# Turning the row maxima ahead of the weighted sum in a self-attention on one Trainium2 core

## The chip, the core and the metric

The kernel runs on one core of a Trainium2 chip. The metric is device time in microseconds (us) of one execution; lower is better. TensorE (PE in the rows; PEld is its weight load) multiplies matrices, VectorE is DVE, ScalarE is ACT, GpSimd is POOL, and SyncE (SP) issues the transfers. Each has its own instruction stream, and the streams wait for one another by semaphores written out by hand.

## The reference, cut to what matters

The reference is one decoder layer over x of shape 4 x 512 x 128: x plus self-attention, plus cross-attention on a context of 77 rows, plus a mixture of eight experts, each on a layer norm of x. The change touches the self-attention alone:

```
xq, xk, xv = x @ wq.T, x @ wk.T, x @ wv.T        # each (4, 512, 1024)
reshape(4, 16, 512, 64)                          # rows of 1024 cut into 16 pieces of 64
p = softmax(xq @ xk.T / 8)                       # 512 x 512 for each of 64 (batch, head)
out = (p @ xv).reshape(4, 512, 1024) @ wo
```

Because the reshape does not transpose, one head is 32 tokens (GT) times 16 pieces (C) of 64 numbers: 512 positions (POS) that attend to one another. The kernel calls such a head a group; there are 64.

## The kernel before, in words

The 2048 tokens are cut into 8 parts of 256 tokens; a part has 8 groups, and a group has 4 steps (KB = 4), so a part has 32 steps, counted by k. Parts 0 and 7 are written out, parts 1 to 6 are a hardware loop of three rounds of two parts.

For a group, the kernel makes the 512 x 512 scores twice. `scores` makes them with queries on the partitions, 128 x 512 a step, so that VectorE can take each row's maximum (`maximum`, L426, which writes the negated maximum into `neg_max`). `scores_t_of` makes them transposed, keys on the partitions, in two matmuls: L604 (keys times queries), and L608, which adds the low halves and, through the rows of ones in `keys_ones` and a row of `q_lo`, the negated maximum. ScalarE then takes the exponential (L365) without any further shift. For L608 the maxima must stand in one row along the free axis. So after the four maxima of a group TensorE multiplies `neg_max` by an identity (`turn_maxima`, L573; "the turn" below) into a part of the output bank `ov`, and ScalarE copies that result in four pieces of 1 x 128 into the row of `q_lo` (`max_row`, L384; "the row copy").

`weighted` (L584, sixteen recorded matmuls) multiplies the exponentials by the values, `totals` (L591, four) multiplies their sum over the four steps, which GpSimd has made, by ones. VectorE then divides (`divide_first`, `divide_last`: L454 to L465).

The steps run staggered. In step k TensorE makes the transposed scores of step k + 3 (LAG_ST), the plain scores of step k + 9 (LAG_SM); in every fourth step of a group it also does the weighted sum and totals of that group g and the turn of group g + 2. Last comes a job of the next part, if the step has one (`JOBS`): the transposes at k = 1, the output projection of the part before at k = 2, eight query-key projections at k = 4, 6, ... 18 (so two in each of groups 1 to 4), four value projections at k = 20, 24, 28, 31 (groups 5 to 7). In this text a query-key group is one of groups 1 to 4 of parts 0 to 6, a value group one of groups 5 to 7 of those. VectorE takes the maximum of step k + 9 in step k, divides the group before around it in a group's first step, and after the maximum of an odd step subtracts what a query-key projection of the step before needs (`rest`, L441 and L442, four instructions). ScalarE evacuates the projections (`evacuate`).

The scores bank `sc` has two halves: `scores` of step m waits for the maxima up to m - 2. The four maxima that a turn in step k = 3 (mod 4) needs end with the maximum of step k + 8, whose scores TensorE made one step before, in the group's third step; VectorE takes that maximum in its own third step.

The bank `ov` has two halves too: group g uses half g mod 2, and the turn of g + 2 goes into the other one, whose group g - 1 must have been divided (`attn_ready`). `weighted` waits until the row copy of group g + 1 has left its half (`max_rows_ready`).

Of the kernel before, what the change touches and what calls it, by code (L numbers as in the profile page):

```python
# [23 lines left out]
HG = 8  # L24
PT = HG * GT
PARTS = B * S // PT
KB = POS // P
# [25 lines left out]
def wait_for(eng, sem, count):  # L53

    if not (isinstance(count, int) and count <= 0):
        eng.wait_ge(sem, count)
# [45 lines left out]
def root(act, work, root_wanted, root_ready, tiles=slice(0, NT), turn=1):  # L102

    act.wait_ge(root_wanted, turn)
    act.activation(work[:, 2, tiles], work[:, 0, tiles], ACT.Sqrt).then_inc(root_ready, 1)
# [10 lines left out]
def statistics(dve, chain, x, stats, moments, rstd, work, root_wanted, root_ready):  # L116
# [18 lines left out]


START = [("s", 0), ("s", 1), ("s", 2), ("s", 3), ("v", 0), ("turn", 0), ("s", 4), ("v", 1), ("s", 5), ("st", 0),
         ("s", 6), ("st", 1), ("v", 2), ("s", 7), ("s", 8), ("v", 3), ("st", 2), ("turn", 1)]


def jobs_of(has_before, has_next):

    return {s: j for s, j in JOBS.items() if (has_before if j[0] == "wo" else has_next)}


def jobs_before(part):

    return (part + 1) * len(FIRST_JOBS)
# [10 lines left out]
def self_attention(nc, sb, psum, sem, t):  # L159
# [34 lines left out]
    st = psum("scoresT", [P, 2, POS], F32)  # L194
# [32 lines left out]
    def bank_of(job, part):  # L227

        kind, i = job
        if kind == "qk" and isinstance(part, int) and part < 0:  # L230
            return (pj, ov)[i // 2 % 2][:, i % 2, :]
        return pj[:, ORDER.index(job) % 2, :]
# [9 lines left out]
    def for_parts(eng, steps):  # L242

        steps(0, 0, False, True)
        with eng.Fori(0, (PARTS - 2) // 2) as r:
            steps(r * 2 + 1, 1, True, True)
            steps(r * 2 + 2, 0, True, True)
        steps(PARTS - 1, (PARTS - 1) % 2, True, False)

    with nc.Block() as block:  # L250
# [89 lines left out]
        @block.scalar  # L340
        def _(act):
            root(act, work, root_wanted, root_ready)
            act.wait_ge(w_loaded, 48)
            for w, cs in WEIGHT_PIECES:
                act.activation(w_hi[:, w, cs], w_raw[:, w, cs], ACT.Copy).then_inc(w_hi_ready, 1)

            def evacuate(job, slot, part):
                (kind, i), bank = job, bank_of(job, part)
                if kind == "xt":
                    act.activation(xT_hi[:], bank[:, 0:PT], ACT.Copy).then_inc(xT_hi_ready, 1)  # L350
                elif kind == "qk":
                    made = bank.rearrange("p (w g t) -> p w g t", w=2, g=HG)
                    for h, own in enumerate(halves):
                        last = act.activation(qk[slot][own, :, :, h * PAIRS + i, :], made[own], ACT.Copy)  # L354
                    last.then_inc(hi_ready, 1)
                elif kind == "v":
                    wait_for(act, ov_full, part * HG + 2 * i + 2 if not isinstance(part, int) or part >= 0 else 0)
                    act.activation(vals[:, 2 * i:2 * i + 2, :, :], bank.rearrange("p (g b d) -> p g b d", g=2, b=KB),
                                   ACT.Copy).then_inc(v_ready, 1)

            def exponentials(m, ml, g):

                act.wait_ge(st_full, m + 1)
                wait_for(act, ov_full, g - 1)
                act.activation(probs[:, ml % PB, :], st[:, ml % 2, :], ACT.Exp, scale=DH ** -0.5).then_inc(p_ready, 1)  # L365

            def steps(part, slot, has_before, has_next):
                jobs = jobs_of(has_before, has_next)
                for k in range(STEPS):
                    if k % KB == 0 and (k > 0 or has_before) and (has_next or k // KB + 1 < HG):  # L370
                        max_row(part * HG + k // KB + 1, k // KB + 1, slot)
                    if has_next or k + LAG_ST < STEPS:
                        ahead = k + LAG_ST
                        exponentials(part * STEPS + ahead, ahead, part * HG + ahead // KB)
                    if k in jobs and jobs[k][0] != "wo":
                        act.wait_ge(job_full, jobs_before(part) + FIRST_JOBS.index(jobs[k]) + 1)
                        evacuate(jobs[k], 1 - slot, part)

            def max_row(g, gl, slot):

                act.wait_ge(max_turned, g + 1)
                row = q_lo[slot if gl < HG else 1 - slot][DH:DH + 1, gl % HG].rearrange("p c t -> p (c t)")
                for b in range(KB):
                    last = act.activation(row[:, b * P:(b + 1) * P], ov[GT * b:GT * b + 1, (gl + 1) % 2, 0:P], ACT.Copy)  # L384
                last.then_inc(max_rows_ready, 1)

            def first(job):
                act.wait_ge(job_full, FIRST_JOBS.index(job) + 1)
                evacuate(job, 0, -1)

            for job in FIRST_JOBS:
                if job[0] != "v":
                    first(job)
            act.activation(ident_r[:], ident[:], ACT.Copy).then_inc(ident_ready, 1)
            act.wait_ge(ones_ready, 5)
            for kind, i in START:
                if kind == "v":
                    first((kind, i))
                elif kind == "turn":
                    max_row(i, i, 0)  # L400
                elif kind == "st":
                    exponentials(i, i, i // KB)
            for_parts(act, steps)
            root(act, t["work2"], root_wanted, root_ready, EARLY_TILES, 2)

# [110 lines left out]
        def _(pe):  # L516
# [52 lines left out]
            def turn_maxima(g, gl):  # L569

                pe.wait_ge(max_ready, (g + 1) * KB)
                wait_for(pe, attn_ready, g - 2)
                pe.matmul(ov[:, (gl + 1) % 2, 0:P], neg_max[:, gl % 4, :], ident_r[:], start=True, stop=True).then_inc(max_turned, 1)  # L573
# [21 lines left out]
            def scores_t_of(part, k, slot):  # L595

                b = k % KB
                g_of = k // KB % HG
                s = slot if k < STEPS else 1 - slot
                flat = lambda w: qk[s][:, w, g_of].rearrange("p c t -> p (c t)")  # L600
                keys = flat(1)[:, b * P:(b + 1) * P]
                out = st[:, k % 2, :]
                wait_for(pe, p_ready, part * STEPS + k - 1)
                pe.matmul(out, keys, flat(0), start=True, stop=False)  # L604
                if b == 0:
                    pe.wait_ge(max_rows_ready, part * HG + k // KB + 1)
                    pe.wait_ge(keys_ones_ready, (part * HG + k // KB + 1) * 32)
                pe.matmul(out, keys_ones[:, k // KB % 2, b * P:(b + 1) * P],  # L608
                          q_lo[s][:, g_of].rearrange("p c t -> p (c t)"), start=False, stop=True).then_inc(st_full, 1)

            def steps(part, slot, has_before, has_next):
                jobs = jobs_of(has_before, has_next)
                for k in range(STEPS):
                    if has_next or k + LAG_ST < STEPS:
                        scores_t_of(part, k + LAG_ST, slot)
                    if has_next or k + LAG_SM < STEPS:
                        ahead = k + LAG_SM
                        if ahead == STEPS:
                            pe.wait_ge(qk_ready, (part + 2) * PAIRS)
                        scores(part * STEPS + ahead, ahead, slot if ahead < STEPS else 1 - slot)  # L620
                    gl = k // KB
                    if k % (2 * KB) == KB - 1:
                        pe.wait_ge(v_ready, part * (HG // 2) + gl // 2 + 1)
                    if k % KB == KB - 1:
                        weighted(part * HG + gl, gl, 0, has_next)
                        weighted(part * HG + gl, gl, 1, has_next)
                        totals(part * HG + gl, gl)
                        if has_next or gl + 2 < HG:
                            turn_maxima(part * HG + gl + 2, gl + 2)
                    if k in jobs:  # L630
                        job = jobs[k]
                        project(job, part - 1 if job[0] == "wo" else part + 1,
                                freed(*job_before(job, part, jobs.values())), part)
# [849 lines left out]
```

## Time and profile before

| | us |
|---|---|
| median of 3 runs | 875.86 (874.23 to 876.32) |
| time of the profiled execution | 872.87 |
| span in its trace | 871.1 |
| TensorE busy in the span | 797.6 |
| VectorE busy | 595.4 |
| ScalarE busy | 448.9 |
| GpSimd busy | 361.5 |

The span runs from the first to the last instruction. A busy share counts the recorded length of instructions; matmuls overlap in the records, so the distance between the starts of two matmuls says more than their length. Self-attention takes the span from about 13 to 520 us; cross-attention and the experts follow.

### The profile page before, as it was taken

Reading aid. Unit: us, or ns where it says so; the run is one execution under the profiler, and the core shown is the slowest. Engines: PE = TensorE matmul, PEld = TensorE weight load, DVE = VectorE, ACT = ScalarE, POOL = GpSimd, SP = SyncE. Lnnn points to the kernel's source line nnn. Section 1 sums busy time; section 2 is a strip of 40 time slices with the busy share of each in tenths; the row PEclk is TensorE's granted clock in tenths of the full one; section 3 lists DMA queues with packets and bytes.
Section 4 is the critical chain, followed back from the end, with each engine's and each line's share of the span. In section 5 each row is a group of like instructions: output and inputs, shape, how many; then the busy total and the mean of one; then the engine's idle time right before and its main releaser. Section 6 shows DMA issues by size and latency. Waiting matters only on the chain. (4 is left out here: it accounts for less than half of the span.)

```text
span 871.1 us, 15683 instructions
## 1 busy us (share of the span) xinstructions
PE 797.6 (92%) x4884; PEld 575.5 (66%) x4884; DVE 595.4 (68%) x1388; ACT 448.9 (52%) x927; POOL 361.5 (41%) x300
## 2 busy tenths in 40 slices
PE   3499999999899998999999996899996789999998
PEld 3266576676675765765766555575664678888887
DVE  5679678597497695796785756568675765555554
ACT  3377567476476575575674644244554522332221
POOL 5055545455355455455454556167764220000000
PEclk9699999999999999999999995799999579999999
DMA  4110201202102102002012029100000000000000
GB/s 148 33 46 19 69 13 38 49 19 50 34 22 55 29 20 69 18 22 68 14 37 50 21 53 228 52 1 0 1 1 0 1 0 2 12 0 12 0 12 12
DMA packets 38209, 29.01 MB, mean 33 GB/s; under 512 B 13536, under 2 KB 37344, under 8 KB 38000
## 3 DMA queue, kind: packets, MB, share of 16 engines
q1 hardware_dynamic: 38128, 28.03, 12.6%
q8 instruction: 39, 0.64, 0.3%
q14 instruction: 42, 0.34, 0.1%
HBM read 10.19 MB, written 1.05 MB: 13 GB/s over the span
## 5 line engine op out<-in xcount | busy, mean ns | idle before, releaser
L323 POOL TENSOR_TENSOR p_sum<-p_sum,probs 128x512 f32<-128x512 f32 x128 | 164.1, 1282 | 182.3 <-ACT probs L365 179.1
L426 DVE TENSOR_REDUCE neg_max<-scores 128x1 fp32r<-128x512 f32 x256 | 171.8, 684 | 38.6 <-PE scores L566 35.8
L365 ACT ACTIVATE probs<-scoresT 128x512 f32<-128x512 f32 x256 | 149.6, 597 | 40.8 <-PE scoresT L608 31.2
L584 PE MATMUL out_and_sum<-probs,vals_self 128*64 128x256 f32 x1024 | 124.6, 385 | 0.0
L384 ACT ACTIVATE q_lo<-out_and_sum 1x128 fp32r<-1x128 f32 x256 | 68.4, 267 | 109.0 <-PE out_and_sum L573 101.7
L604 PE MATMUL scoresT<-qk 128*128 128x512 f32 x256 | 113.8, 445 | 5.7 <-issue 5.5
L566 PE MATMUL scores<-qk 128*128 128x512 f32 x256 | 104.2, 409 | 8.8 <-DMA qk<-qk 8.4
L608 PE MATMUL scoresT<-q_lo,keys_ones 128*128 128x512 f32 x256 | 103.4, 404 | 6.9 <-ACT q_lo L384 6.0
L320 POOL TENSOR_TENSOR p_sum<-probs 128x512 f32<-128x512 f32 x64 | 81.7, 1276 | 67.5 <-ACT probs L365 66.6
L1239 ACT ACTIVATE gate<-g 128x512 f32<-128x512 f32 x72 | 42.9, 597 | 119.3 <-PE u L1360 119.3
L1314 DVE TENSOR_TENSOR hidden<-gate,u 128x512 f32<-128x512 f32 x72 | 49.3, 687 | 77.7 <-ACT gate L1239 77.4
L584 PEld LDWEIGHTS out_and_sum<-probs,vals_self 128*64 128x64 f32 x1024 | 67.8, 136 | 49.2 <-issue 16.7
L1371 PEld LDWEIGHTS y<-down,hidden 128*128 128x128 f32 x576 | 75.7, 195 | 8.9 <-issue 3.7
L1371 PE MATMUL y<-down,hidden 128*128 128x128 f32 x576 | 76.2, 278 | 3.2 <-DVE hidden L1314 3.2
L846 POOL TENSOR_TENSOR e_lo<-e,e_hi 128x512 fp32r<-128x512 f32 (+1 forms) x40 | 52.1, 1303 | 51.8 <-ACT e_hi L920 51.8
L354 ACT ACTIVATE qk<-projected 64x512 fp32r<-64x512 f32 x120 | 70.6, 588 | 3.1 <-PE projected L540 2.3
L604 PEld LDWEIGHTS scoresT<-qk 128*128 128x128 f32 x256 | 48.7, 190 | 34.3 <-issue 18.0
L566 PEld LDWEIGHTS scores<-qk 128*128 128x128 f32 x256 | 49.0, 192 | 25.5 <-issue 9.9
L454 DVE STREAM_TRANSPOSE turned<-out_and_sum 128x256 f32<-128x256 f32 x64 | 28.8, 450 | 51.1 <-PE out_and_sum L591 50.3
L608 PEld LDWEIGHTS scoresT<-q_lo,keys_ones 128*128 128x128 f32 x256 | 49.0, 191 | 14.6 <-issue 6.8
L441 DVE TENSOR_TENSOR q_lo<-projected,qk 64x256 fp32r<-64x256 f32 x120 | 50.4, 420 | 4.7 <-ACT qk L354 3.0
L919 ACT ACTIVATE e<-scores 128x512 f32<-128x512 f32 (+1 forms) x40 | 23.9, 598 | 52.5 <-PE scores L1121 52.5
(204 smaller groups left out, 1465.3 us busy)
## 6 DMA issues: line engine op xcount, KB each, us to landing
qk<-qk SPq DMA_DIRECT2D x128, 64.0 KB, 2.0
keys_ones<-qk SPq DMA_DIRECT2D x128, 64.0 KB, 2.0
ctx_rep<-in_ctxT SPq DMA_DIRECT2D x4, 616.0 KB, 7.6
up<-in_up SPq DMA_DIRECT2D x2, 1024.0 KB, 6.8
x_res<-in_x SPq DMA_DIRECT2D x4, 256.0 KB, 3.6
down<-in_down SPq DMA_DIRECT2D x1, 1024.0 KB, 9.0
out<-x_res SPq DMA_DIRECT2D x4, 256.0 KB, 2.3
attn<-in_wqT SPq DMA_DIRECT2D x1, 512.0 KB, 5.2
```

The lines of the kernel that those rows point to most:

```text
L320: pool.tensor_tensor(total, probs[:, (ml - 1) % PB, :], probs[:, ml % PB, :], ALU.add).then_inc(sum_step, 1)
L323: pool.tensor_tensor(total, total, probs[:, ml % PB, :], ALU.add)\
L354: last = act.activation(qk[slot][own, :, :, h * PAIRS + i, :], made[own], ACT.Copy)
L365: act.activation(probs[:, ml % PB, :], st[:, ml % 2, :], ACT.Exp, scale=DH ** -0.5).then_inc(p_ready, 1)
L384: last = act.activation(row[:, b * P:(b + 1) * P], ov[GT * b:GT * b + 1, (gl + 1) % 2, 0:P], ACT.Copy)
L426: dve.tensor_reduce(neg_max[:, ml // KB % 4, ml % KB * GT:ml % KB * GT + 1], sc[:, ml % 2, :], AX.X, ALU.max, negate=True).then_inc(max_re ...
L566: pe.matmul(sc[:, ml % 2, :], flat(0)[:, b * P:(b + 1) * P], flat(1), start=True, stop=True)\
L584: pe.matmul(ov[DH * odd:DH * odd + DH, gl % 2, 0:HALF], vals[:, gl, b, :], probs[:, (gl * KB + b) % PB, HALF * odd:HALF * odd + HALF], sta ...
L604: pe.matmul(out, keys, flat(0), start=True, stop=False)
L608: pe.matmul(out, keys_ones[:, k // KB % 2, b * P:(b + 1) * P], q_lo[s][:, g_of].rearrange("p c t -> p (c t)"), start=False, stop=True).the ...
L846: pool.tensor_tensor(p_lo[0:r, n % 4], e[0:r, n % 2], p_hi[0:r, n % 4].bitcast(F32), ALU.subtract)\
L1371: last = pe.matmul(y[:, e % 2, i * D:(i + 1) * D], hidden[:, c % 3, i * P:(i + 1) * P], down[:, c, :], start=(c % 2 == 0 and i == 0), stop ...
```

## The change: the turn ahead of the weighted sum, the row copy in the same step

On TensorE the turn of group g + 2 moves from behind `totals` of group g to a place ahead of `weighted` of group g, in the same step. On ScalarE the row copy that answers to it moves from the start of the next step (ahead of that step's exponential) to the end of the same step, behind its exponential and ahead of the evacuation of a job. In the opening the turn of group 1 moves ahead of the third transposed scores. Nothing is added or taken away; what each instruction waits for is unchanged.

```diff
-         ("s", 6), ("st", 1), ("v", 2), ("s", 7), ("s", 8), ("v", 3), ("st", 2), ("turn", 1)]
+         ("s", 6), ("st", 1), ("v", 2), ("s", 7), ("s", 8), ("v", 3), ("turn", 1), ("st", 2)]
 ...
 # ScalarE
                 for k in range(STEPS):
-                    if k % KB == 0 and (k > 0 or has_before) and (has_next or k // KB + 1 < HG):
-                        max_row(part * HG + k // KB + 1, k // KB + 1, slot)
                     if has_next or k + LAG_ST < STEPS:
                         ahead = k + LAG_ST
                         exponentials(part * STEPS + ahead, ahead, part * HG + ahead // KB)
+                    if k % KB == KB - 1 and (has_next or k // KB + 2 < HG):
+                        max_row(part * HG + k // KB + 2, k // KB + 2, slot)
 ...
 # TensorE
                     gl = k // KB
+                    if k % KB == KB - 1 and (has_next or gl + 2 < HG):
+                        turn_maxima(part * HG + gl + 2, gl + 2)
                     if k % (2 * KB) == KB - 1:
                         pe.wait_ge(v_ready, part * (HG // 2) + gl // 2 + 1)
                     if k % KB == KB - 1:
                         weighted(part * HG + gl, gl, 0, has_next)
                         weighted(part * HG + gl, gl, 1, has_next)
                         totals(part * HG + gl, gl)
-                        if has_next or gl + 2 < HG:
-                            turn_maxima(part * HG + gl + 2, gl + 2)
```

## Rows read from the trace of the kernel before

**Rows 1.** Busy time by stretch, 60 to 500 us: stretch, length, each engine's busy us.

```profile
60.00:500.00 440.00, 429.72 (x2944) 288.90 (x2941) 335.79 (x738) 276.03 (x613) 228.89 (x183) 0.99 0.15 36
```

**Rows 2.** Waits, 0 to 600 us: waiter, releaser: us in total, times, longest.

```profile
ACT q_lo L384 <- PE out_and_sum L573: 101.7, 55, 2.5
...
DVE x_res L447 <- PE projected L554: 20.5, 7, 3.0
...
PE scoresT L608 <- ACT q_lo L384: 6.0, 12, 0.8
```

**Rows 3.** Timeline of TensorE, two query-key groups: start us, length us, engine, line.

```profile
192.14 0.40 PE L566 MATMUL scores<-qk 128*128 128x512 f32 x1
192.46 1.95 PE L584 MATMUL out_and_sum<-probs,vals_self 128*64 128x256 f32 x16
194.24 0.60 PE L591 MATMUL out_and_sum<-p_sum,ones 128*64 128x256 f32 x4
194.77 0.33 PE L573 MATMUL out_and_sum<-ident_r,neg_max 128*128 128x128 f32 x1
194.93 0.45 PE L604 MATMUL scoresT<-qk 128*128 128x512 f32 x1
...
195.45 0.40 PE L566 MATMUL scores<-qk 128*128 128x512 f32 x1
...
199.51 1.95 PE L584 MATMUL out_and_sum<-probs,vals_self 128*64 128x256 f32 x16
```

**Rows 4.** Timeline of VectorE, the same stretch; x2 is two instructions in one row.

```profile
192.94 1.29 DVE L426 TENSOR_REDUCE neg_max<-scores 128x1 fp32r<-128x512 f32 x2
```

**Rows 5.** Busy time by stretch of L426 alone, VectorE: x is the count.

```profile
0.00:193.80 193.80, 58.98 (x89) 0.96 0.18 49
```

**Rows 6.** Busy time by stretch of L566 alone: TensorE's matmuls, then its weight loads.

```profile
0.00:192.30 192.30, 36.38 (x89) 17.10 (x89) 0.96 0.19 49
```

**Rows 7.** Timeline of VectorE, the first query-key group of part 2.

```profile
174.75 0.69 DVE L426 TENSOR_REDUCE neg_max<-scores 128x1 fp32r<-128x512 f32 x1 [0.32 <-PE scores L566]
...
178.49 1.29 DVE L426 TENSOR_REDUCE neg_max<-scores 128x1 fp32r<-128x512 f32 x2
```

**Rows 8.** Timeline of TensorE, the same group.

```profile
174.31 0.40 PE L566 MATMUL scores<-qk 128*128 128x512 f32 x1
```

**Rows 9.** Timeline of the opening: VectorE's write, and TensorE released by it.

```profile
14.77 0.42 DVE L435 TENSOR_TENSOR xT_lo<-projected,xT_hi 128x256 fp32r<-128x256 f32 x1
15.25 0.58 PE L538 MATMUL projected<-xT_hi,wqk_hi 128*128 128x256 f32 x1 [1.01 <-DVE xT_lo L435]
```

**Rows 10.** Timeline, value groups of part 2 (groups 5, 6 and 7).

```profile
206.38 1.95 PE L584 MATMUL out_and_sum<-probs,vals_self 128*64 128x256 f32 x16
...
213.02 1.95 PE L584 MATMUL out_and_sum<-probs,vals_self 128*64 128x256 f32 x16
...
218.33 2.12 DVE L426 TENSOR_REDUCE neg_max<-scores 128x1 fp32r<-128x512 f32 x3 [0.39 <-PE scores L566]
...
219.66 1.95 PE L584 MATMUL out_and_sum<-probs,vals_self 128*64 128x256 f32 x16
```

**Rows 11.** Timeline, two groups of the last part.

```profile
488.69 1.95 PE L584 MATMUL out_and_sum<-probs,vals_self 128*64 128x256 f32 x16
...
494.65 0.67 DVE L426 TENSOR_REDUCE neg_max<-scores 128x1 fp32r<-128x512 f32 x1
...
494.96 1.95 PE L584 MATMUL out_and_sum<-probs,vals_self 128*64 128x256 f32 x16
```

**Rows 12.** Timeline, the border from part 1 to part 2.

```profile
164.24 1.10 ACT L384 ACTIVATE q_lo<-out_and_sum 1x128 fp32r<-1x128 f32 x4
164.30 0.40 PE L604 MATMUL scoresT<-qk 128*128 128x512 f32 x1
...
165.48 0.49 PE L608 MATMUL scoresT<-q_lo,keys_ones 128*128 128x512 f32 x1 [0.78 <-ACT q_lo L384]
```

**Rows 13.** Timeline of TensorE behind the loop's first jump back.

```profile
226.04 0.79 PE L604 MATMUL scoresT<-qk 128*128 128x512 f32 x1 [2.74 <-issue]
```

## The prediction, on record before the result

> **What bounds the kernel now.** I read the busy time by stretch first. From 60 to 500 us, all self-attention, TensorE is busy for 429.72 of 440 us at a granted clock of 0.99, the upper of its two levels (2.4 GHz); VectorE follows with 335.79, ScalarE with 276.03 [rows 1]. So a change pays there only if it takes waits or work from TensorE's own stream, and costs whatever it puts in. Then the table of waits. Its large entry for the moved work is ScalarE waiting 101.7 us for the turn, but that is idle time of an engine with room. What reaches TensorE is the third row: L608 waits for the copied row 12 times, 6.0 us in all [rows 2]. That is about all that an earlier row can win. Last I read the timeline around the turn, to see how long before it its maxima are ready, because the change takes away the weighted sum and totals that now stand between.
>
> **Where the maxima stand.** Take a query-key group of part 2. The plain scores of its fourth step start at 192.14, the weighted sum at 192.46, the totals at 194.24, the turn at 194.77, the next transposed scores at 194.93 [rows 3]. The scores at 192.14 are the 89th of the kernel [rows 6], so the turn of that step needs 88 maxima. VectorE started two at 192.94, of which the second is the 89th [rows 4, 5]. The 88th thus starts at 192.94 and, at 0.69 each, ends at about 193.6. Now that is 1.2 us ahead of the turn. In the new order TensorE would reach the turn at about 192.5 and find the maximum missing for 1.1 us; the weighted sum, whose operands are ready, stands behind it in the same stream.
>
> **The cost in a query-key group.** Shifting one start is not the loss of each group, so I follow the loop that now closes: turn, weighted sum, totals, transposed scores, plain scores, VectorE's three maxima and four subtractions, turn. Measured from the start of a weighted sum:
> - to the totals 194.24 - 192.46 = 1.78; to the next transposed scores 0.53, the distance that totals keep to what follows them now (194.77 - 194.24); to the plain scores 195.45 - 194.93 = 0.52 [rows 3]. The turn's own 194.93 - 194.77 = 0.16 is gone from here. Sum 2.83.
> - to the maximum of these scores 174.75 - 174.31 = 0.44, in a group where VectorE waited for them [rows 7, 8]. 3.27 in all. VectorE is free by then: from the awaited maximum it has one more, four subtractions of 0.4, and the first half of a division that itself waits for the totals.
> - from that maximum to the end of the one that the next turn needs 178.49 - 174.75 + 0.69 = 4.43 [rows 7]. VectorE works without a pause here, so an earlier start of anything else doesn't shorten it. 7.70.
> - back to the next weighted sum: 0.06 from VectorE's write to TensorE, as in the opening (14.77 + 0.42 against 15.25) [rows 9], 0.16 for the turn, and a pause between matmuls of different shape. Four totals at 1.78 / 16 = 0.11 take 0.44, and the turn stands 0.53 behind their start [rows 3], so I take 0.08 for the pause: 0.30. The trace has no turn ahead of a weighted sum; I bound this piece by 0.22 (no pause) and 0.45 (the pause and a restart of twice that length), and stay near the middle.
>
> The new period is 8.0 us; now it is 199.51 - 192.46 = 7.05 [rows 3]. That is +0.95 for each of 4 x 7 = 28 groups: **+26.6 us**. VectorE's and TensorE's work, which overlapped across the turn, take turns instead. The first query-key group of a part pays the same, as it is the one from which I took the 4.43.
>
> **Value groups.** VectorE isn't full here, but its maximum comes 0.4 us after the scores. Three maxima start at 218.33 and take 2.12, so the second ends at about 218.33 + 0.71 + 0.69 = 219.73, where the weighted sum now starts at 219.66 [rows 10]. From the weighted sum at 213.02 that is 6.71, less the 0.16 of the turn, plus 0.30: 6.85 against 219.66 - 213.02 = 6.64, +0.21. The first of the three value groups already takes 213.02 - 206.38 = 6.64 to its successor but 206.38 - 199.51 = 6.87 from its predecessor [rows 3, 10], a delay that is there in any case; I put it at zero. Two groups of each of 7 parts: 14 x 0.21 = **+2.9 us**. In group 0 VectorE waits for the output projection, 7 times, 2.9 us each [rows 2], so its maxima are early there: nothing.
>
> **The last part** has no projections, but layer-norm statistics between VectorE's maxima. The maximum needed starts at 494.65 and takes 0.67; 495.32 - 488.69 - 0.16 + 0.30 = 6.77 against 494.96 - 488.69 = 6.27 [rows 11]: +0.50 in five groups (the sixth turn is that of group 0), **+2.5 us**.
>
> **What the earlier row wins.** At the border of parts the copy at 164.24 stands behind the evacuation of the last value projection; L604 at 164.30 is followed by its L608 only at 165.48 [rows 12]. Without the wait that distance is about 0.26, as 195.45 - 194.93 holds two such steps [rows 3]: 1.18 - 0.26 = 0.92 won. In the new order the row is copied ahead of that evacuation, well before. Seven borders, of which two are the loop's jumps back, where TensorE sits 2.74 us for something other than the row [rows 13]. So 5 x 0.92 = **-4.6 us**. Of the other waits for the row (12 in all, 6.0 us [rows 2], less five such as this 0.78) about 2.1 us is left. In the last part they vanish too, but VectorE's maxima set the pace there (that is in the 6.77), so I count only what lies at the opening and the end, 0.5: **-0.5 us**. The bounds are 0 and 2.1.
>
> The rest costs nothing: GpSimd's sums, SyncE's transfers and the divisions keep their order, and each group is longer than before, so they have more time. ScalarE's exponential of the next step waits behind the row copy no longer; the one of the fourth step stands ahead of it. Should the copy block ScalarE until the late turn, the evacuation of the third step's projection is already ahead of it; 101.7 us of idle time is the cover [rows 2].
>
> **Sum.** 26.6 + 2.9 + 2.5 - 4.6 - 0.5 = +26.9. On the profiled execution: 872.87 + 26.9 = 899.8. That execution lies 3.0 us under the median of the runs, 875.86, so for a median I predict **903 us**. The bounds of the 0.30 act on 28 + 14 + 5 = 47 groups: -0.08 x 47 = -3.8 and +0.15 x 47 = +7.1. With 1.6 less or 0.5 more for the opening and the end, the likeliest case has 897 to 910.
>
> **The rivals.**
> - *VectorE's backlog is paid once per part* (chance 0.12). If VectorE finds work throughout, its own packed period decides; from 178.49 to 192.94 it did two groups, 7.22 each [rows 4, 7], 0.2 above TensorE's 7.05. Then a part pays 1.1 us once and 0.2 three times: 7 x 1.7 = 12, and with 2.9 + 2.5 - 5.1 the total is +12, 888. For it: VectorE is nearly full in these groups. Against: its division and first maximum of a group need the totals and scores that now come behind the turn; it decides only if they were ready when VectorE reaches them.
> - *Faster* (0.05). The turn costs nothing because the maximum is ready, and all waits for the row go: -6.0 or so, 870. Its place is the fourth step: it decides if the 88th maximum ends before 192.5. For it: 6.0 us of waits for the row are real. Against: the counts put that end at 193.6.
> - *The clock falls* (0.06). Behind the jump back, after 2.74 us without work, L604 takes 0.79 instead of 0.45 [rows 3, 13]: the lower level, 1.2 GHz. If the weighted sum and totals behind each of the 28 new pauses ran at that level, they would take their 1.78 + 0.53 once more: 28 x 2.3 = +64 on top, about 967. Against: after the border's wait of 0.78 the next L608 takes 0.49, far from 0.79 [rows 12]; the new waits are 0.8 to 1.1. The Trainium skill (TensorE: Matmul & The Clock Gate, "A second HAM failure mode: psum-queue depth-cycling") says that short, frequent idle times between groups of matmuls can make the clock oscillate between its levels. By that rule the time would be the 967; the border rows, where one such wait leaves the clock up, speak against it, though no stretch of this trace has such a wait in every group.
> - *No change* (0.03): the +32 and the -5 are both mis-sized until they meet.
>
> **Chances.** The forecast keeps 0.74. Runs of this kernel can't tell less than about 0.3%, 2.6 us, from no change. Slower by more: 0.74 + 0.12 + 0.06 = 0.92; same 0.03; faster 0.05. The range for 8 in 10 reaches from the rival at 888 to the likeliest case's upper bound: 888 to 910.
>
> **What would show it right or wrong.** In the profile after: the turn (L573) waits for L426 in query-key groups, about 0.8 us each in the steady run, some 20 to 30 us in all; weighted sums 8.0 us apart in query-key groups, 6.85 in value groups; TensorE busy for less of 60 to 500; ScalarE's wait for the turn remains; L608 no longer waits for the row. The step most in doubt is that the 4.43 and the 2.83 add up instead of overlapping. If weighted sums stand 7.2 apart, the first rival is right; if 7.05, the maxima weren't late and I am wrong altogether. A granted clock under 0.95 between 60 and 500 is the third.

## The result, and the profile after

| | us |
|---|---|
| before, median of 4 runs beside the changed kernel | 875.9 (874.23 to 876.32) |
| after, median of 4 runs | 899.19 (895.61 to 901.05) |
| ratio | 1.0278, interval 1.0254 to 1.0302 |
| profiled execution, before and after | 872.87 and 901.05 |
| span in the trace, before and after | 871.1 and 899.3 |

The change costs 2.8%. The two profiled executions stand 28.2 us apart, the medians 23.3: the profiled one of after is the slowest of its four, that of before lies 3.0 under its median, so the sums below, which go by the traces, are some microseconds too high for a median.

The busy time by stretch, after, over the same 440 us and over one query-key group of part 2 (columns as in [rows 1]):

```profile
60.00:500.00 440.00, 409.31 (x2807) 280.59 (x2808) 321.65 (x684) 266.58 (x582) 215.37 (x172) 0.99 0.15 35
185.92:193.90 7.98, 7.12 (x47) 5.20 (x46) 7.12 (x17) 5.60 (x13) 4.18 (x4) 1.00 0.08 18
```

TensorE was busy for 429.72 us of the first stretch [rows 1] and is now for 409.31: some 20 us of idle time came into the stream that sets the end. In the group of 7.98 us TensorE and VectorE are each busy 7.12 and each idle 0.86. Neither is full; they wait for each other in turn.

The table of waits, after, 0 to 640 us:

```profile
ACT probs L365 <- PE scoresT L608: 140.1, 71, 4.6
...
PE out_and_sum L573 <- DVE neg_max L426: 26.7, 34, 0.9
...
ACT q_lo L384 <- PE out_and_sum L573: 4.9, 5, 1.2
...
PE scoresT L608 <- DMA keys_ones<-qk: 1.9, 1, 1.9
```

The second row is new and holds most of the loss: 34 turns wait for a maximum, 26.7 us (28 in query-key groups, five in the last part, one in the opening). L608 no longer waits for the copied row at all, where it did 12 times before [rows 2]. ScalarE's 101.7 us of waiting for the turn [rows 2] are down to 4.9, but it gained no time by that: its wait for transposed scores is up from 31.2 us on the page of before to 140.1.

TensorE's timeline, after, from one weighted sum to the next (the counterpart of [rows 3]):

```profile
192.38 0.40 PE L566 MATMUL scores<-qk 128*128 128x512 f32 x1
193.64 0.33 PE L573 MATMUL out_and_sum<-ident_r,neg_max 128*128 128x128 f32 x1 [0.86 <-DVE neg_max L426]
193.90 1.95 PE L584 MATMUL out_and_sum<-probs,vals_self 128*64 128x256 f32 x16
195.68 0.60 PE L591 MATMUL out_and_sum<-p_sum,ones 128*64 128x256 f32 x4
196.21 0.50 PE L604 MATMUL scoresT<-qk 128*128 128x512 f32 x1
...
196.79 0.40 PE L566 MATMUL scores<-qk 128*128 128x512 f32 x1
...
201.63 0.33 PE L573 MATMUL out_and_sum<-ident_r,neg_max 128*128 128x128 f32 x1 [0.86 <-DVE neg_max L426]
```

VectorE's timeline, after, the same group:

```profile
192.89 1.29 DVE L426 TENSOR_REDUCE neg_max<-scores 128x1 fp32r<-128x512 f32 x2
...
196.33 0.45 DVE L454 STREAM_TRANSPOSE turned<-out_and_sum 128x256 f32<-128x256 f32 x1 [0.48 <-PE out_and_sum L591]
...
197.22 0.69 DVE L426 TENSOR_REDUCE neg_max<-scores 128x1 fp32r<-128x512 f32 x1 [0.21 <-PE scores L566]
...
200.89 1.29 DVE L426 TENSOR_REDUCE neg_max<-scores 128x1 fp32r<-128x512 f32 x2
```

Read the two together. Turns are 201.63 - 193.64 = 7.99 apart. VectorE's pair at 192.89 has the needed maximum first; it ends at about 192.89 + 0.69 = 193.58, and the weighted sum starts 0.32 later. Then VectorE runs dry: its division waits 0.48 for the totals that the late turn pushed back, and its first maximum 0.21 for the plain scores at 196.79. From that maximum, 197.22, to the end of the one that the next turn wants, 200.89 + 0.69 = 201.58, it works without a pause: 4.36 us.

A value group and the border between parts 1 and 2, after (timeline of all engines, the counterpart of [rows 12] is the last two lines):

```profile
166.09 2.11 DVE L426 TENSOR_REDUCE neg_max<-scores 128x1 fp32r<-128x512 f32 x3 [0.39 <-PE scores L566]
...
167.08 0.40 PE L566 MATMUL scores<-qk 128*128 128x512 f32 x1
...
167.53 0.19 PEld L573 LDWEIGHTS out_and_sum<-ident_r,neg_max 128*128 128x128 f32 x1 [0.44 <-DVE neg_max L426]
167.53 0.33 PE L573 MATMUL out_and_sum<-ident_r,neg_max 128*128 128x128 f32 x1
...
167.79 1.95 PE L584 MATMUL out_and_sum<-probs,vals_self 128*64 128x256 f32 x16
167.90 1.11 ACT L384 ACTIVATE q_lo<-out_and_sum 1x128 fp32r<-1x128 f32 x4
...
171.24 0.60 ACT L358 ACTIVATE vals_self<-projected 128x512 f32<-128x512 f32 x1 [2.23 <-PE projected L548]
...
171.90 0.40 PE L604 MATMUL scoresT<-qk 128*128 128x512 f32 x1
172.13 0.39 PE L608 MATMUL scoresT<-q_lo,keys_ones 128*128 128x512 f32 x1
```

The row is copied by 169.01, 2.2 us ahead of the evacuation that it used to stand behind, and L608 follows its L604 after 0.23 instead of 1.18. In the value group the turn starts 0.45 behind the scores. Its matmul has no bracket, but its weight load waited 0.44 for the maximum; where the maximum is ready the turn starts 0.23 behind the scores (lag10_17_again below).

To place the whole difference I took the distances between the starts of the 64 weighted sums in both traces, and summed what changed by kind of group. The third column is for one group.

| after against before | groups | each | sum, us |
|---|---|---|---|
| query-key groups | 28 | +0.92 to +1.01 | +26.3 |
| value groups, first of three | 7 | +0.07 in the mean | +0.5 |
| value groups, the other two | 14 | +0.25 in the mean | +3.5 |
| last part | 5 | +0.47 to +0.58 | +2.7 |
| borders of parts, the loop's two jumps left out | 5 | -1.26 to -1.33 | -6.4 |
| up to the first weighted sum; last part, sixth to seventh weighted sum | | +0.49, -0.79 | -0.3 |
| the loop's two jumps back | 2 | +0.24, +1.41 | +1.6 |
| sum | | | +27.9 |

The spans differ by 28.2; the other 0.3 lies behind the last weighted sum. The jumps differ from trace to trace by between -1.6 and +1.7 in the kernels below, whatever their order, so I don't count that line as the change's.

### The profile page after: what moved, and what is told of

The parts are those of the page before. It is cut to its first block and busy times, and to the rows that moved or that the text cites. A ratio compares the mean times of both kernels' runs of the same rounds, so it can differ in the third digit from the quotient of the medians.

```text
span 899.3 us, 15683 instructions
## 1 busy us (share of the span) xinstructions
PE 797.2 (89%) x4884; PEld 580.1 (65%) x4884; DVE 599.0 (67%) x1388; ACT 452.4 (50%) x927; POOL 361.2 (40%) x300
## 5 line engine op out<-in xcount | busy, mean ns | idle before, releaser
L365 ACT ACTIVATE probs<-scoresT 128x512 f32<-128x512 f32 x256 | 149.7, 598 | 149.8 <-PE scoresT L608 140.1
L426 DVE TENSOR_REDUCE neg_max<-scores 128x1 fp32r<-128x512 f32 x256 | 173.3, 688 | 43.1 <-PE scores L566 40.6
L604 PE MATMUL scoresT<-qk 128*128 128x512 f32 x256 | 115.6, 452 | 7.4 <-issue 6.2
L566 PE MATMUL scores<-qk 128*128 128x512 f32 x256 | 103.8, 408 | 10.8 <-DMA qk<-qk 8.4
L608 PE MATMUL scoresT<-q_lo,keys_ones 128*128 128x512 f32 x256 | 102.1, 399 | 1.9 <-DMA keys_ones<-qk 1.9
L604 PEld LDWEIGHTS scoresT<-qk 128*128 128x128 f32 x256 | 48.7, 190 | 51.1 <-issue 39.4
L566 PEld LDWEIGHTS scores<-qk 128*128 128x128 f32 x256 | 49.0, 192 | 26.5 <-issue 9.0
L441 DVE TENSOR_TENSOR q_lo<-projected,qk 64x256 fp32r<-64x256 f32 x120 | 50.3, 419 | 4.7 <-ACT qk L354 3.0
L608 PEld LDWEIGHTS scoresT<-q_lo,keys_ones 128*128 128x128 f32 x256 | 49.1, 192 | 5.4 <-issue 2.3
L442 DVE TENSOR_TENSOR qk<-projected,qk 64x256 fp32r<-64x256 f32 x120 | 50.3, 419 | 0.8
```

Of the source, the lines that this page charges most:

```text
L426: dve.tensor_reduce(neg_max[:, ml // KB % 4, ml % KB * GT:ml % KB * GT + 1], sc[:, ml % 2, :], AX.X, ALU.max, negate=True).then_inc(max_re ...
L566: pe.matmul(sc[:, ml % 2, :], flat(0)[:, b * P:(b + 1) * P], flat(1), start=True, stop=True)\
```

## Experiments

The kernel before was timed beside each set of runs: median 873.03 for row_only, turn_only, rest_late and turn_half; 872.57 for one_twice, lag10, lag10_17 and start_only; 874.96 for the other three. In the text the distances between weighted sums are summed as in the table above, each kernel against the trace of before.

**The two halves apart.** row_only is the kernel before with ScalarE's half of the diff alone:

```diff
-                    if k % KB == 0 and (k > 0 or has_before) and (has_next or k // KB + 1 < HG):
-                        max_row(part * HG + k // KB + 1, k // KB + 1, slot)
 ...
+                    if k % KB == KB - 1 and (has_next or k // KB + 2 < HG):
+                        max_row(part * HG + k // KB + 2, k // KB + 2, slot)
```

turn_only is the other half: the changed kernel with these lines put back.

> Only ScalarE's row copy moves (to the end of the same step); TensorE's turn and the opening stay as before. The serial-loop theory (the cost is the turn waiting for its last maximum, the gain is the row copied ahead of the last value evacuation): no cost, only the border gain, 5 x 0.92 = 4.6 us, so about 871 against 876. Rival (the gain needs the earlier turn as well, because the copy now holds up the evacuation): about 876, no change.

Measured: 867.25 us, ratio 0.9935 (0.9922 to 0.9948).

> Only TensorE's turn moves ahead of the weighted sum (and in the opening); ScalarE's row copy stays at the start of the next step. Serial-loop theory: the full cost without the border gain, 899 + 4.6 = about 904. Rival (the cost is ScalarE blocked by a row copy that waits in the earlier step): about 876.

Measured: 905.75 us, ratio 1.0372 (1.0355 to 1.039). So the change is a gain and a larger loss: about -6 from the row copy, about +33 from the turn, +27 together, between the 23.3 of the medians and the 28.2 of the traces. The border in row_only, timeline of TensorE and ScalarE:

```profile
161.10 0.33 PE L573 MATMUL out_and_sum<-ident_r,neg_max 128*128 128x128 f32 x1
...
161.46 1.10 ACT L384 ACTIVATE q_lo<-out_and_sum 1x128 fp32r<-1x128 f32 x4 [2.20 <-PE out_and_sum L573]
162.59 0.60 ACT L358 ACTIVATE vals_self<-projected 128x512 f32<-128x512 f32 x1
...
163.17 0.40 PE L604 MATMUL scoresT<-qk 128*128 128x512 f32 x1
163.41 0.40 PE L608 MATMUL scoresT<-q_lo,keys_ones 128*128 128x512 f32 x1
```

The turn stands where it stood before, and the row is copied right behind it, ahead of the evacuation: L608 follows its L604 after 0.24. ScalarE waits 2.20 us for the turn there, and TensorE shows no wait for it. The borders shrink by 1.03 to 1.12 each in row_only and by 0.19 to 0.21 in turn_only; the two add up to the 1.26 to 1.33 of the whole change. The query-key groups grow by 26.4 us in turn_only and by 0.3 in row_only.

The waits of turn_only, 60 to 530 us:

```profile
PE out_and_sum L573 <- DVE neg_max L426: 25.4, 31, 0.9
...
PE scoresT L608 <- ACT q_lo L384: 3.9, 5, 0.8
```

The same wait for maxima as after (25.6 us over this stretch there), and the five waits for the row at the borders are back.

**VectorE's maxima earlier, TensorE's order kept.** rest_late is the changed kernel with the four subtractions of a group's first query-key projection one step later, behind the maximum that the turn wants:

```diff
-                    if k - 1 in jobs and jobs[k - 1][0] == "qk":
-                        rest(jobs[k - 1], 1 - slot, part)
+                    for j in (k - 1, k - 2):
+                        if j in jobs and jobs[j][0] == "qk" and k - j == (2 if j % KB == 0 else 1):
+                            rest(jobs[j], 1 - slot, part)
```

> The changed kernel, but VectorE does the subtractions of every first query-key projection of a group one step later, behind the maximum that the turn waits for instead of ahead of it. Same instructions, same work. Serial-loop theory: that maximum is ready about 1.7 us earlier, the turn's waits in query-key groups go, 28 x 0.93 = 26 us come back less up to 4 us because VectorE's own packed period is 7.2: 873 to 877. Rival (the cost is in TensorE's new order itself, its changes of tile shape around the turn, or in the blocked row copy): 899.

Measured: 873.84 us, ratio 1.0006 (0.9992 to 1.0021). Its waits, 60 to 530 us (lines are one further down):

```profile
PE out_and_sum L574 <- DVE neg_max L426: 2.3, 5, 0.9
```

A query-key group in its timeline of all engines:

```profile
175.60 1.37 DVE L426 TENSOR_REDUCE neg_max<-scores 128x1 fp32r<-128x512 f32 x2
...
176.89 0.41 DVE L441 TENSOR_TENSOR q_lo<-projected,qk 64x256 fp32r<-64x256 f32 x1
...
177.33 0.39 PE L567 MATMUL scores<-qk 128*128 128x512 f32 x1
...
177.56 0.22 PE L574 MATMUL out_and_sum<-ident_r,neg_max 128*128 128x128 f32 x1
```

The maxima come first, the subtractions behind them, and the turn starts 0.23 behind the scores. All 26 us of the query-key groups are gone (-0.7 against before: -0.2 in the first two of a part, +0.1 and +0.2 in the others), with TensorE's order as in the changed kernel: it is not the order that costs, but the maximum being late for it. What is left of the gain at the borders is eaten by the value groups (+6.2, of which 2.2 in the first of three are new with this edit) and the last part (+1.9).

**Half of the weighted sum ahead of the turn.** turn_half puts the turn between the two halves of `weighted`:

```diff
-                    if k % KB == KB - 1 and (has_next or gl + 2 < HG):
-                        turn_maxima(part * HG + gl + 2, gl + 2)
 ...
                         weighted(part * HG + gl, gl, 0, has_next)
+                        if has_next or gl + 2 < HG:
+                            turn_maxima(part * HG + gl + 2, gl + 2)
                         weighted(part * HG + gl, gl, 1, has_next)
```

> The changed kernel, but the turn stands between the two halves of the weighted sum. Serial-loop theory: 0.89 us of matmuls cover the wait again, the loop's period falls from 7.98 to about 7.2, so most of the 26 us come back; if each further change of tile shape costs TensorE 0.1, twice in 62 groups adds up to 12 us. 873 without that, 885 with it. Rival (any turn ahead of the totals costs the same): 895 to 899.

Measured: 876.99 us, ratio 1.005 (1.0038 to 1.0062). TensorE's timeline:

```profile
185.97 0.40 PE L566 MATMUL scores<-qk 128*128 128x512 f32 x1
186.30 1.08 PE L584 MATMUL out_and_sum<-probs,vals_self 128*64 128x256 f32 x8
187.31 0.33 PE L573 MATMUL out_and_sum<-ident_r,neg_max 128*128 128x128 f32 x1
187.57 1.08 PE L584 MATMUL out_and_sum<-probs,vals_self 128*64 128x256 f32 x8
188.48 0.60 PE L591 MATMUL out_and_sum<-p_sum,ones 128*64 128x256 f32 x4
...
193.51 1.08 PE L584 MATMUL out_and_sum<-probs,vals_self 128*64 128x256 f32 x8
```

One microsecond of ready work, 187.31 - 186.30 = 1.01, covers the missing maximum: no matmul is shown waiting, and the period is 193.51 - 186.30 = 7.21. The query-key groups cost +4.3 in place of +26.3. The split itself has a price in TensorE's stream: from the scores to the totals it takes 188.48 - 185.97 = 2.51, against 183.50 - 181.34 = 2.16 in lag10_17_again below, where the turn stands whole ahead of the weighted sum and nothing waits either.

**VectorE's chain made longer.** one_twice is the changed kernel with one subtraction (L441) of each group's first query-key projection done a second time, into a spare tile (the kernel's lines stand up to three further down):

```diff
+    spare = sb("spare", [P, HG, GT], F32R)
 ...
+                        if h == 0 and i % 2 == 0 and not (isinstance(part, int) and part < 0):
+                            dve.tensor_tensor(spare[lower], half[own, 0], q_hi, ALU.subtract)
```

> The changed kernel, but one of VectorE's four subtractions ahead of the awaited maximum is done twice (the second result goes to a spare tile), once in each of 28 query-key groups. Serial-loop theory: VectorE's stretch is on the loop, so each group is longer by the whole 0.43 us: +12 us on the changed kernel, ratio to the kernel before about 1.041. Rival (VectorE has slack there, the wait is for something else): ratio stays 1.028.

Measured: 907.31 us, ratio 1.0386 (1.0348 to 1.0424), 8.1 over the 899.19 of the changed kernel, which was timed on another occasion; the intervals of the two ratios don't touch. The doubled instruction and the original in VectorE's timeline:

```profile
186.04 0.41 DVE L443 TENSOR_TENSOR spare<-projected,qk 64x256 fp32r<-64x256 f32 x1
186.37 0.41 DVE L444 TENSOR_TENSOR q_lo<-projected,qk 64x256 fp32r<-64x256 f32 x1
```

The turn in TensorE's timeline:

```profile
188.76 0.33 PE L576 MATMUL out_and_sum<-ident_r,neg_max 128*128 128x128 f32 x1 [1.21 <-DVE neg_max L427]
...
197.07 0.33 PE L576 MATMUL out_and_sum<-ident_r,neg_max 128*128 128x128 f32 x1 [1.21 <-DVE neg_max L427]
```

The busy time of that stretch:

```profile
188.76:197.07 8.31, 7.10 (x46) 5.20 (x46) 7.45 (x18) 5.60 (x12) 4.11 (x4) 1.00 0.08 19
```

The period grows from 7.98 to 197.07 - 188.76 = 8.31, which is the 0.33 between the starts of the two subtractions, and the turn's wait from 0.86 to 1.21. TensorE's work is the same 7.1 us, VectorE's goes from 7.12 to 7.45, and the granted clock stays at 1.00. So VectorE's chain lies on TensorE's path in full. The miss against the expected size is the price of one more instruction: it is the distance of starts, 0.33, not the recorded length, and the query-key groups of the traces grow by 9.1 in all, about 28 x 0.33.

**One more step of lead.** The maximum can also be made ready by making its scores earlier. lag10 is the changed kernel with the plain scores ten steps ahead instead of nine; the two halves of `sc` still suffice, since only the order moves:

```diff
-LAG_ST, LAG_SM = 3, 9
+LAG_ST, LAG_SM = 3, 10
 ...
-         ("s", 6), ("st", 1), ("v", 2), ("s", 7), ("s", 8), ("v", 3), ("turn", 1), ("st", 2)]
+         ("s", 6), ("st", 1), ("v", 2), ("s", 7), ("s", 8), ("v", 3), ("s", 9), ("turn", 1), ("st", 2)]
```

> The changed kernel with plain scores and maxima one step further ahead (LAG_SM 10 instead of 9, one more plain score in the opening). Nothing of the turn or the row copy is moved. Serial-loop theory: the maximum that the turn needs is taken a whole step earlier, so no turn waits and only the gains of the earlier order are left: borders 6.4 us, 0.2 in each of 28 query-key groups (as the first two of a part showed with the late subtractions), about 2 in the last part; against it doubled queries that arrive about 0.9 us late at step 22 of 7 parts, 6 us. About 8 us under the kernel before, ratio 0.991, between 0.984 and 0.998. Rival (TensorE's new order itself costs): ratio 1.01 or more.

Measured: 866.34 us, ratio 0.9927 (0.9903 to 0.9951). The query-key groups go from +26.3 to -3.7, the borders stay won (-1.26 to -1.32 each). What remains is in the first value group of a part, +0.84 to +1.09 each, +6.3 in all. There the plain scores of the next part begin, now a step sooner, and in six of the seven parts they wait for the transfer that doubles their queries, which needs the last query-key projection, of step 18. TensorE's timeline:

```profile
145.21 0.50 PE L566 MATMUL scores<-qk 128*128 128x512 f32 x1 [0.87 <-DMA qk<-qk]
```

lag10_17 moves that projection one step up:

```diff
-JOBS = {1: ("xt", 0), 2: ("wo", 0), **{4 + 2 * i: ("qk", i) for i in range(PAIRS)},
+JOBS = {1: ("xt", 0), 2: ("wo", 0), **{min(4 + 2 * i, 17): ("qk", i) for i in range(PAIRS)},
```

> As lag10, and the last query-key projection of a part at step 17 instead of 18, so that its subtractions, and with them the doubled queries for the next part, come a step earlier. Serial-loop theory: the 6 us of late queries go too, ratio about 0.984. If the queries aren't late, the same as lag10.

Measured: 863.96 us, ratio 0.9897 (0.9868 to 0.9925), with the first value groups at +3.0 instead of +6.3: half of what was expected to go went, and the scores still wait 0.3 to 0.8 us for the transfer. It was timed once more beside a control, lag10_17_old, which has the same lead and jobs but both halves of the change undone, so the order of before:

> The same variant with the turn and the row copy in their new places, on the same chip as the control: ratio 0.987 to 0.993.

Measured: 864.87 us, ratio 0.9887 (0.986 to 0.9915).

> Control: maxima one step further ahead and the last query-key projection at step 17, as in the faster variant, but the turn and the row copy in their old places. If that variant's gain comes from the change under study (the wait being covered): no gain here, ratio to the kernel before 1.000 to 1.004, as later doubled queries cost up to 0.4 us in each of 7 parts. Rival (the further lead itself is what is faster): ratio about 0.99.

Measured: 875.67 us, ratio 1.0012 (0.9995 to 1.0029). The lead and the earlier projection alone are worth nothing that can be measured; the same move of turn and row costs 2.8% at a lead of nine steps and wins 1.2% (864.87 against 875.67) at this lead of ten. No run has the row copy alone moved at ten, so how much of the 1.2% is the turn's own is not shown; at nine the row alone won 0.65%. TensorE's timeline in lag10_17_again:

```profile
181.34 0.40 PE L566 MATMUL scores<-qk 128*128 128x512 f32 x1
181.57 0.22 PE L573 MATMUL out_and_sum<-ident_r,neg_max 128*128 128x128 f32 x1
181.73 1.95 PE L584 MATMUL out_and_sum<-probs,vals_self 128*64 128x256 f32 x16
183.50 0.60 PE L591 MATMUL out_and_sum<-p_sum,ones 128*64 128x256 f32 x4
184.04 0.50 PE L604 MATMUL scoresT<-qk 128*128 128x512 f32 x1
...
188.57 1.95 PE L584 MATMUL out_and_sum<-probs,vals_self 128*64 128x256 f32 x16
```

Turn at 0.23 behind the scores, weighted sum 0.16 behind the turn, the next one 188.57 - 181.73 = 6.84 later, against 7.05 before [rows 3]. The control keeps the waits for the row, 0 to 600 us:

```profile
PE scoresT L608 <- ACT q_lo L384: 6.1, 12, 0.8
```

**Too early.** lag10_16 moves the later projections up further, to steps 4, 6, 8, 10, 12, 14, 15 and 16, to clear the first value group altogether (against lag10_17, the line cut to what differs):

```diff
-**{min(4 + 2 * i, 17): ("qk", i) for i in range(PAIRS)},
+**{min(4 + 2 * i, 9 + i): ("qk", i) for i in range(PAIRS)},
```

> As that variant, with the last two query-key projections of a part at steps 15 and 16. If doubled queries still arrive late there (about 0.36 us in each of 7 parts), that goes: 0.3% less than the variant with step 17. If VectorE's steps 15 to 17, each now with a subtraction, make the turn wait instead: no gain or a loss.

Measured: 869.48 us, ratio 0.9943 (0.9926 to 0.996), slower than lag10_17. The first value groups do gain (-1.8), but the fourth query-key group pays 1.6 to 1.7 each, which puts the 28 at +7.6. TensorE's timeline there:

```profile
197.44 0.50 PE L604 MATMUL scoresT<-qk 128*128 128x512 f32 x1 [0.66 <-ACT probs L365]
...
198.78 0.50 PE L566 MATMUL scores<-qk 128*128 128x512 f32 x1 [0.62 <-DVE neg_max L426]
```

Now the transposed scores wait for ScalarE's exponentials and the plain scores for a half of `sc`. ScalarE has three projections to evacuate in the steps 14 to 16, VectorE their subtractions in the steps 15 to 17; which of the two sets the loss was not separated.

**The opening alone.** start_only is the kernel before with the first hunk of the diff, the turn of group 1 ahead of the third transposed scores.

> Only the opening's order is changed (the turn of group 1 ahead of the third transposed scores). Every theory: within half a us of the kernel before; the first weighted sum starts within 0.5 us of 51.8.

Measured: one run, 873.29 us, beside 872.57. Its first weighted sum is 0.24 later and all groups stand as before. L608 no longer waits 0.62 for the row in the opening, but the L604 ahead of it waits 1.02 for an exponential, as it does after. One run can't tell that from nothing.

## Why the prediction was right, and where not

The predicted sign and mechanism hold, and 899.19 lies 3.8 under the predicted 903: by medians the change is +23.3 where +27 was forecast. In the traces the sum of the terms, +26.9, stands beside +27.9, or +26.3 without the jumps; part of this closeness is luck, as the value groups cost 1.1 more and the borders won 1.8 more than was put down. By its steps:

- **Query-key groups, +26.6 predicted, +26.3 measured.** The loop was put together from pieces as 8.0 and is 7.98. The piece that no trace of before showed, 0.30 from the end of the maximum to the weighted sum, is 0.32; TensorE's 2.83 is 2.89 and VectorE's 4.43 is 4.36, misses that cancel. The step called most in doubt, that TensorE's 2.83 and VectorE's 4.43 add up, is what one_twice shows (0.33 more on VectorE is 0.33 more in the period) and rest_late and lag10 from the other side: with the maximum early, all of it goes.
- **Value groups, +2.9 predicted, +4.0 measured.** The two later ones pay 0.25 instead of 0.21; the first one, put at zero, pays 0.07.
- **The last part, +2.5 predicted, +2.7 measured**, where the layer-norm statistics pace VectorE.
- **Borders, -4.6 predicted, -6.4 measured.** This term was mis-sized: 1.29 each instead of 0.92. row_only gives 1.03 to 1.12 for the row alone: L608 follows its L604 after 0.24, which is the 0.94 foreseen, and the scores behind it start about 0.1 sooner as well. turn_only gives another 0.19 to 0.21, which I had not counted. The same 0.2 shows in lag10 in the query-key groups whose maximum is ready: where nothing is late, the new order is shorter. "What the earlier row wins" went by the wait alone.
- **Opening and end, -0.5 predicted, -0.3 measured**, but as +0.49 at the opening and -0.79 in the last part between the sixth and the seventh weighted sum, not as a gain at both. start_only gives 0.24 of the opening. For the rest, the turn ahead of the first weighted sum is late for its maximum and waits 0.18 in the trace of after; no run isolates it.
- **"ScalarE's wait for the turn remains" missed.** In the new order ScalarE's next exponential comes only behind the late weighted sum, so its idle time moved to the wait for transposed scores, 140.1 us, and the one for the turn fell to 4.9. It costs next to nothing in either place: in the whole self-attention TensorE waits for exponentials twice, 1.2 us in all.

Of the rivals, *VectorE's backlog paid once per part* falls: every query-key group is about 7.98, not 7.22. Its number fits rest_late, where the first two groups of a part take 6.85, the third and fourth 7.15 and 7.23. The 7.21 of turn_half is better read as TensorE's own: it holds the 0.35 that the split adds from scores to totals, and the two later value groups of a part stand 0.35 above those of lag10 too, though VectorE is idle for 2.7 us in each. *Faster* falls at nine steps of lead, by the place that it named: the 88th maximum ends 0.97 us after TensorE gets to the turn (193.58 against 192.38 + 0.23). At ten steps its condition holds and lag10_17 is 1.0 to 1.1% faster. *The clock falls* is refuted: a pause of 0.86 us in every 7.98 leaves the granted clock at 1.00 over the group (second row of the first fence), and one of 1.21 in every 8.31 does too (one_twice). The Trainium skill (TensorE: Matmul & The Clock Gate, "A second HAM failure mode: psum-queue depth-cycling") describes a clock that oscillates under frequent short idle times between groups of matmuls; at pauses of this size and spacing the trace doesn't show it.

Why the ready weighted sum could not run in the 0.86 us is that TensorE's matmuls start in the order of its stream: in every timeline shown with the turn ahead of it, the weighted sum starts behind its turn, as at 193.90 behind 193.64 above. The Trainium skill (TensorE: Matmul & The Clock Gate, "Step-by-step: what each phase is for") says the same, that only weight loads are pulled ahead; the trace agrees.

The 0.2 us that the new order wins where the maximum is ready is read, not isolated. In lag10_17_again the totals are followed by the transposed scores after 0.54 instead of the 0.69 with the turn between [rows 3], and the way from the scores to the weighted sum is 0.39 with the turn in it, against 0.32 without it; the rest lies in the transposed scores of the fourth step. Which of these is cause stays open.

## What to carry to other kernels

An instruction that waits for another engine should stand behind work that is ready, not ahead of it, unless what it waits for is finished by then; one count of which producer's instruction it needs, and one row of when that ends, decides it (here 0.97 us late, 28 times). When two engines alternate, neither need be full: look for a period that is the sum of one's stretch and the other's, and shift the producer by one step before giving up the order. A change of two halves is worth splitting: here the half on ScalarE alone wins 0.65%, and the whole with one more step of lead and one projection a step earlier 1.0 to 1.1%.

## What the runs showed of the hardware beyond that

- The added subtraction and the original start 0.33 us apart though each is recorded as 0.41 long (one_twice), and the period grows by that 0.33: here added work cost the distance of starts.
- Between matmuls of different tile shape lies about 0.1 to 0.2 us, an estimate from two places: totals (128*64) to transposed scores (128*128) is 0.54 with 4 x 0.11 of totals in it (lag10_17_again), and two more changes of shape a group go with 0.35 more from scores to totals (turn_half).
- The distances across the loop's two jumps back differ by 0.3 and 1.2 us between two traces of one and the same kernel (lag10_17 and lag10_17_again), and stand between 1.6 under and 1.7 over those of before in all the kernels here: more than most single terms.
